# Back-edge weights summed per cell within each chunk of edges and written by plain transfers, and the matrix cleared after the input loads

## The diff under test

The preparation now loads the edges chunk by chunk, forms one key per edge (destination x 3125 + source) and turns both key and cell by TensorE. Per chunk, TensorE spreads the keys along a row, VectorE marks which pairs of edges have equal keys (and counts earlier equals of each edge), and TensorE sums the weights of equal edges. The first edge of a cell carries the sum to its cell, every other edge writes to a word of its own behind the matrix. So `back` is written, with no addition, by plain indirect transfers, still 392: 168, 168 and 56 beside the three stages. The first part waits for its chunks' sums. The first destinations, now one per chunk, go by DRAM into `first_i`. The clearing waits for the edge and node loads and copies a zeroed tile a fifth as wide five times per row.

```diff
-WAYS_B = 4
-NB = NT + WAYS_B
-STEPS_B = EC // WAYS_B
-HALF_B = 7
+NB = NT + (EC + 127) // 128
+BP = EC // 4
+HALF_B = 28
+DUMP = NT * 128 * NB * TN
...
-        back = dram("back", (NT * 128 * NB * TN, 1))
+        back = dram("back", (DUMP + EP, 1))
+        first_tab = dram("first_tab", (EC,), I32)
...
+                    act.wait_ge(s_in, 240)
+                    act.wait_ge(s_x, 16)
                     for k in range(NT):
-                        nc.scalar.dma_start(back[k * (128 * NB * TN):(k + 1) * (128 * NB * TN), :].rearrange("(p r) o -> p (r o)", p=128),
-                                            acc[:, 0:NB * TN]).then_inc(s_zero, 16)
+                        nc.scalar.dma_start(back[k * (128 * NB * TN):(k + 1) * (128 * NB * TN), :].rearrange("(p a r) o -> p a (r o)", p=128, a=5),
+                                            acc[:, 0:NB * TN // 5].unsqueeze(1).to_broadcast([128, 5, NB * TN // 5])).then_inc(s_zero, 16)
...
+        part1, part2, ROUNDS = 3, 6, EC // (2 * HALF_B)
+        def back_cells(block, scope, ready):
+            brow = sb("bk_row", [BP, 4 * CH * 4], F32, scope)
+            bd, bt, ba, be, bs, bk = (sb(k, [BP, 4 * CH], F32, scope) for k in ("bk_d", "bk_t", "bk_a", "bk_e", "bk_s", "bk_k"))
+            own, turn, firsts = (sb(k, [BP, 4], F32, scope) for k in ("bk_own", "bk_turn", "bk_firsts"))
+            firsts_i = sb("bk_firsts_i", [BP, 4], I32, scope)
+            key, cell, seen = (sb(k, [128, EC], F32, scope) for k in ("bk_key", "bk_cell", "bk_seen"))
+            dump = sb("bk_dump", [128, EC], F32, scope)
+            match = sb("bk_match", [128, 8, CH], F32, scope)
...
+                sp.dma_start(brow[:], rec_dst.rearrange("(i s) f -> i (s f)", s=4 * CH)).then_inc(s_row, 16)
...
+                c(g.memset(first_i[:], 0))
+                c(g.iota(dump[:], [[128, EC]], base=0, channel_multiplier=1, allow_small_or_imprecise_dtypes=True))
+                c(g.tensor_scalar(dump[:], dump[:], float(DUMP), None, ALU.add))
+                floor(turn[:], item_no[0:BP, :], 128, 0.498)
+                c(g.tensor_scalar(turn[:], turn[:], float(TN - 128 * row), None, ALU.mult))
+                c(g.tensor_scalar(own[:], item_no[0:BP, :], float(row), float(NT * TN), ALU.mult, ALU.add))
+                c(g.tensor_tensor(own[:], own[:], turn[:], ALU.add))
+                pool.wait_ge(s_row, 16)
...
+                c(g.tensor_scalar(bk[:], bd[:], float(N), None, ALU.mult))
+                c(g.tensor_tensor(bk[:], bk[:], bs[:], ALU.add))
...
+                pool.drain().then_inc(s_pre, 1)
+                pool.dma_start(first_tab.rearrange("(i q) -> i q", q=4), firsts_i[:]).then_inc(s_fi, 16)
+                pool.wait_ge(s_fi, 16)
+                for t in range(NB - NT):
+                    n = min(128, EC - t * 128)
+                    pool.dma_start(first_i[0:n, t:t + 1], first_tab[t * 128:t * 128 + n].rearrange("(p o) -> p o", o=1)).then_inc(s_fi, 16)
+                pool.wait_ge(s_fi, 16 + 16 * (NB - NT))
+            def vector(dve):
+                c = Chain(dve, sem("bk_vc"))
+                v = nc.vector
+                def by_chunk(t, b):
+                    return t[:].rearrange("e (i q) -> e q i", q=4), bank[b][:, 0:EC].rearrange("e (q i) -> e q i", q=4)
+                dve.sem_inc(s_match, 2)
+                dve.sem_inc(s_sums, 2)
+                dve.wait_ge(s_tr, 1)
+                v.tensor_copy(*by_chunk(key, 6)).then_inc(s_ev, 1)
+                v.tensor_copy(*by_chunk(cell, 7)).then_inc(s_ev, 1)
+                dve.wait_ge(s_tr, 2)
+                v.tensor_copy(*by_chunk(back_w, 6)).then_inc(s_ev, 1)
+                dve.wait_ge(s_ev, 3)
+                def matches(n, i):
+                    for b in range(2):
+                        at = n * 2 + b
+                        dve.wait_ge(s_rows, at + 1)
+                        dve.wait_ge(s_sums, at + 1)
+                        for k in range(4):
+                            j = n * 8 + (b * 4 + k)
+                            last = v.scalar_tensor_tensor(match[:, b * 4 + k, :], bank[6 + b][:, k * CH:(k + 1) * CH], key[:, bass.ds(j, 1)],
+                                                          upto[:], ALU.is_equal, ALU.mult, accum_out=seen[:, bass.ds(j, 1)])
+                        last.then_inc(s_match, 1)
+                for lo, hi in ((0, part1 * 2 * HALF_B), (part1 * 2 * HALF_B, EC)):
+                    with dve.Fori(lo // 8, hi // 8) as i:
+                        matches(i, i)
+                    dve.wait_ge(s_sums, hi // 4 + 2)
+                    c(v.tensor_copy(back_w[:, lo:hi], bank[1][:, lo:hi]))
+                    c(v.tensor_scalar(seen[:, lo:hi], seen[:, lo:hi], 1.0, None, ALU.is_equal))
+                    c(v.tensor_tensor(cell[:, lo:hi], cell[:, lo:hi], dump[:, lo:hi], ALU.subtract))
+                    c(v.tensor_tensor(cell[:, lo:hi], cell[:, lo:hi], seen[:, lo:hi], ALU.mult))
+                    c(v.tensor_tensor(back_at[:, lo:hi], cell[:, lo:hi], dump[:, lo:hi], ALU.add))
+                    dve.drain().then_inc(ready, 1)
+            def tensor(pe):
+                def by_part(t, b):
+                    for q in range(4):
+                        nc.tensor.transpose(bank[b][:, q * BP:(q + 1) * BP], t[:, q, :], ident[0:BP, 0:BP])
+                def rows(g, b):
+                    pe.wait_ge(s_match, g + 1)
+                    for k in range(4):
+                        last = nc.tensor.transpose(bank[6 + b][:, k * CH:(k + 1) * CH], key[:, g * 4 + k:g * 4 + k + 1].to_broadcast([128, CH]), ident[:])
+                    last.then_inc(s_rows, 1)
+                def sums(g, b):
+                    pe.wait_ge(s_match, g + 3)
+                    for k in range(4):
+                        j = g * 4 + k
+                        last = nc.tensor.matmul(bank[1][:, j:j + 1], match[:, b * 4 + k, :], back_w[:, j:j + 1], start=True, stop=True)
+                    last.then_inc(s_sums, 1)
+                pe.wait_ge(s_pre, 1)
+                by_part(chunks(bk), 6)
+                by_part(chunks(ba), 7)
+                pe.drain().then_inc(s_tr, 1)
+                pe.wait_ge(s_ev, 1)
+                by_part(f[:, :, :, 3], 6)
+                pe.drain().then_inc(s_tr, 1)
+                pe.wait_ge(s_ev, 3)
+                rows(0, 0)
+                for g in range(EC // 4):
+                    if g + 1 < EC // 4:
+                        rows(g + 1, (g + 1) % 2)
+                    sums(g, g % 2)
+            return vector, tensor
...
         def send_back(name, pool, first, last):
             s_stage, s_turn = sem(name + "_stage"), sem(name + "_turn")
-            s_sent = [sem(name + f"_sent{q}") for q in range(WAYS_B)]
-            at_flat = back_at[:].rearrange("p s q -> p (s q)")
-            w_flat = back_w[:].rearrange("p s q -> p (s q)")
-            wide = HALF_B * WAYS_B
-            def half(g, r, h, begin):
-                at = (g * 2 + h) * wide
-                nc.gpsimd.tensor_copy(stage_bp[:, h, :], at_flat[:, bass.ds(at, wide)]).then_inc(s_stage, 1)
-                nc.gpsimd.tensor_copy(stage_bw[:, h, :], w_flat[:, bass.ds(at, wide)]).then_inc(s_stage, 1)
+            s_free = [sem(name + f"_free{h}") for h in range(2)]
+            def half(g, r, h, first_use):
+                if not first_use:
+                    pool.wait_ge(s_free[h], r * (16 * HALF_B))
+                at = (g * 2 + h) * HALF_B
+                nc.gpsimd.tensor_copy(stage_bp[:, h, :], back_at[:, bass.ds(at, HALF_B)]).then_inc(s_stage, 1)
+                nc.gpsimd.tensor_copy(stage_bw[:, h, :], back_w[:, bass.ds(at, HALF_B)]).then_inc(s_stage, 1)
                 pool.wait_ge(s_stage, r * 4 + (2 * h + 2))
-                for s in range(HALF_B):
-                    for q in range(WAYS_B):
-                        k = s * WAYS_B + q
-                        if not (begin and h == 0 and s == 0):
-                            pool.wait_ge(s_sent[q], r * (32 * HALF_B) + 16 * (h * HALF_B + s))
-                        pool.sem_inc(s_turn, 1)
-                        nc.gpsimd.indirect_dma_start(back, bass.IndirectOffsetOnAxis(ap=stage_bp[:, h, k:k + 1], axis=0),
-                                                     stage_bw[:, h, k:k + 1], None, compute_op=ALU.add).then_inc(s_sent[q], 16)
+                pool.sem_inc(s_turn, 1)
+                for k in range(HALF_B):
+                    nc.gpsimd.indirect_dma_start(back, bass.IndirectOffsetOnAxis(ap=stage_bp[:, h, k:k + 1], axis=0),
+                                                 stage_bw[:, h, k:k + 1], None).then_inc(s_free[h], 16)
             for h in range(2):
                 half(first, 0, h, True)
-            with pool.Fori(1, last - first) as r:
-                for h in range(2):
-                    half(r + first, r, h, False)
-            for q in range(WAYS_B):
-                pool.wait_ge(s_sent[q], (last - first) * 32 * HALF_B)
+            if last - first > 1:
```

(79 more changed lines are left out.)

## What the kernel has to compute

```python
h = jnp.maximum(_layernorm(x), 0.0)
x = x + attention(h, src, dst)              # two layers, softmax over the edges of a destination
...
feat_out = h @ W_out + b_out
a_in  = segment_sum(feat_in[src] * iw[:, None], dst, num_segments=N)
a_out = segment_sum(feat_out[dst] * ow[:, None], src, num_segments=N)
xi = concatenate((a_in, a_out), axis=1) @ W_x2i + b_x2i
...                                         # sigmoid and tanh gates
```

## The kernel as it stood

| What | us |
|---|---|
| measured, median of 3 (2827.58 to 2830.51) | 2828.65 |
| profiled execution, its span | 2820.22, 2818.4 |
| GpSimd, transfers into `back` (L1251), 392 of them | 631.1 busy, 1610 ns mean |
| TensorE busy, VectorE busy | 1874.6, 1477.4 |
| opening stage | 0 to 159 |
| projection and softmax 1; last transfer into `back` beside it issued; first gather | 161 to 456; 439; 463.65 |
| projection and softmax 2; first gather after it | 994 to 1192; 1323.63 |
| batch normalisation, to the last store issued; first gather after it | 1850 to 1942; 2085.06 |

### One profiled run, no edit

The page is one execution under the profiler, slowest core; times in us unless marked ns, Lnnn a source line. Parts: engine busy times, 40 slices in busy tenths (PEclk is TensorE's granted clock), DMA queues, the critical chain, the costliest instruction groups (busy, mean ns, idle before and its releaser), DMA issues. The chain is left out here.

```text
span 2818.4 us, 41593 instructions
## 1 busy us (share of the span) xinstructions
PE 1874.6 (67%) x8329; PEld 1150.6 (41%) x8330; DVE 1477.4 (52%) x4260; ACT 485.9 (17%) x1904; POOL 1877.2 (67%) x1744
## 2 busy tenths in 40 slices
PE   0045763787777755401898988961029999999996
PEld 0034661333333335400333333331017777777762
DVE  3036997777777658701555555553014444444456
ACT  0031002555555540000000000010000000000014
POOL 0047885777777778887777777778866666666642
PEclk9996555766766685555655555565559999999999
DMA  9727962333333339622333333333235555555523
GB/s 394 321 68 133 157 113 42 106 104 104 106 105 105 104 51 247 136 0 21 104 105 105 104 105 105 105 55 46 0 98 186 181 167 166 179 178 179 182 84 116
DMA packets 185011, 349.93 MB, mean 124 GB/s; under 512 B 83803, under 2 KB 104467, under 8 KB 178570
## 3 DMA queue, kind: packets, MB, share of 16 engines
q0 software_dynamic: 117152, 165.48, 25.9%
q1 hardware_dynamic: 64218, 137.63, 16.1%
q10 hardware_dynamic: 3600, 46.40, 3.9%
HBM read 282.57 MB, written 66.82 MB: 124 GB/s over the span
## 5 line engine op out<-in xcount | busy, mean ns | idle before, releaser
L1020 POOL DMA_INDIRECT ag_rowb<-z_tab,ag_ixb x832 | 788.1, 947 | 285.8 <-issue 221.1
L1158 PE MATMUL bank<-ag_rowb,ag_selb 128*125 128x257 f32 (+1 forms) x1664 | 705.2, 522 | 377.5 <-DMA ag_rowb<-h_tab,ag_ixb 182.1
L1130 DVE TENSOR_TENSOR acc<-acc,bank 125x261 f32 (+2 forms) x1248 | 528.8, 424 | 508.2 <-PE bank L1158 503.8
L1251 POOL DMA_INDIRECT back<-stage_bw,stage_bp x392 | 631.1, 1610 | 129.4 <-issue 105.8
L1158 PEld LDWEIGHTS bank<-ag_rowb,ag_selb 128*125 128x125 f32 x1664 | 346.6, 240 | 730.7 <-DVE ag_selb L1110 292.4
L1020 POOL DMA_INDIRECT ag_rowb<-h_tab,ag_ixb x416 | 394.8, 949 | 235.2 <-PE bank L1158 122.2
L1162 PE MATMUL bank<-ag_scl,ag_selb 128*125 128x261 f32 x832 | 397.3, 586 | 139.3 <-ACT ag_scl L1040 74.4
L1600 PE MATMUL bank<-hb,base_block 125*125 125x257 f32 (+1 forms) x1450 | 372.8, 380 | 0.0
L1162 PEld LDWEIGHTS bank<-ag_scl,ag_selb 128*125 128x125 f32 x832 | 176.6, 260 | 359.5 <-issue 256.1
L1600 PEld LDWEIGHTS bank<-hb,base_block 125*125 125x125 f32 (+1 forms) x1450 | 271.5, 187 | 44.2
L1040 ACT ACTIVATE ag_scl<-ag_rowb,w_all 128x64 f32<-128x64 f32 x832 | 237.9, 333 | 0.0
(11 more groups left out here) (266 smaller groups left out, 1437.8 us busy)
## 6 DMA issues: line engine op xcount, KB each, us to landing
back<-acc ACTq DMA_DIRECT2D x25, 1812.5 KB, 45.2
base_block<-back SPq DMA_DIRECT2D x25, 1812.5 KB, 8.4
es_rows_l<-row_local SPq DMA_DIRECT2D x104, 256.0 KB
es_rows_o<-row_other SPq DMA_DIRECT2D x104, 256.0 KB
ag_rowb<-z_tab,ag_ixb POOLq DMA_INDIRECT x832, 2.7
ag_rowb<-h_tab,ag_ixb POOLq DMA_INDIRECT x416, 6.0
back<-stage_bw,stage_bp POOLq DMA_INDIRECT x392, 3.0
z_tab<-pr_res SPq DMA_DIRECT2D x50, 125.0 KB
```

What stands on the lines that cost most here:

```text
L1020: nc.gpsimd.indirect_dma_start(rows[:, k % RB, 0:D], None, table, bass.IndirectOffsetOnAxis(ap=ix[:, k:k + 1], axis=0)).then_inc(s_rows[k ...
L1130: nc.vector.tensor_tensor(o, o, bank[k % BANKS][0:TN, 0:W], ALU.add).then_inc(s_added, 1)
L1158: nc.tensor.matmul(o[:, 0:W], sel[:, k % RING, :], rows[:, k, 0:W], start=True, stop=True).then_inc(s_product, 1)
L1251: nc.gpsimd.indirect_dma_start(back, bass.IndirectOffsetOnAxis(ap=stage_bp[:, h, k:k + 1], axis=0), stage_bw[:, h, k:k + 1], None, compute ...
```

## Forecast, written ahead of the run

Transfers were taken to hold stages two and three, and the added first-stage work to lie wholly on the path: 105 and 130 us removed, about 192 added, net -43, about 2790; predicted 2795 us, range 2740 to 2895.

## On the chip

The edit cost 1.4% of the run time.

The changed kernel takes 2866.63 us, median of four runs (2865.64 to 2867.73), beside 2828.11 for the kernel before on the same chip, median of four: 1.4% slower, ratio 1.0140 with a 95% interval from 1.0128 to 1.0152. The profiled execution took 2866.42 us, its span is 2864.5.

A forecast was written before the change was run, and what follows sets the result against it.

The forecast's parts named there:

- The clearing: Opening stage: later clearing frees the weight load, but ScalarE still issues 46 MB in smaller pieces; zero, give or take 25 us.
- the loop's price per group: New loop before the first softmax: about 1.65 us per group of four chunks, four products bound by 0.21 us weight loads; 162 us.
- The clock: New loop on TensorE: the 1.65 us a group was given as the price at the full clock.
- The forecast of a slower end: New loop: TensorE gets half its clock, about 2.7 us a group, 265 us, time near 2890; chance of slower 0.36.
- Transfers without addition: GpSimd's transfers into the matrix: from 1.55 us to the gather's 0.95, with the same gap of 0.30.
- The second projection and softmax: Second stage: 168 transfers take 210 us in place of 321, ending near 1210; about 105 us go.
- The batch normalisation: Third stage: 56 transfers in place of 112, 70 us, so the table's store ends it; about 130 us go.
- The copies around the loop: First stage, the ends of the new loop: 8 us added.
- The longer preparation: First stage, ahead of the softmax: more GpSimd preparation and a store and reload of first destinations, about 22 us added.

## Afterwards

### Why the prediction was wrong

The forecast was about 2795 us, faster; the kernel took 2866.63, slower than the 2828.11 before.

**The main cause.** The loop that finds equal keys and sums their weights stands ahead of the first softmax on TensorE and VectorE, with nothing as long beside it, and takes 241.7 us; the cheaper transfers give back 95.8 and 125.2 us in the stages that they had held. With the loop left out, and the words of a transfer sent to places far apart, the kernel takes 2622.31 us, 244 less than with it, and 236.4 of that falls in the stretch that holds the loop. So nearly all of the loop is on the path, and it alone turns a gain of some 200 us into a loss.

**The step that failed: the loop's price per group.** The prediction put 1.65 us on a group of four chunks and 162 us on the loop's 98 groups; the trace has 2.45 and 241.7. It took the four products of a group as four weight loads of 0.21 us, from a row of the opening stage in which eight small products took 1.71 us. Those eight were records, and the source has four products there: a product of f32 is two records, each behind a load of its own, about 0.196 us from start to start. A group therefore has eight, 1.56 us, and not four, 0.84: that is 0.72 of the 0.80 us that were missing. The remaining 0.89 are the transposes, 0.22 each, the upper end of what was taken for them (0.1 to 0.22). The count could be read off before: the same source line executes a product four times there and the trace lists eight. That the number of records sets the price was tested: with one product of four columns a group, two records in place of eight, the kernel took 2759.96 us. With all eight, on the same chip and from the same start of the stage within 1 us, it took 2856.96 (with the old clearing put back), 97 us or 0.99 a group more.

**The clock.** The prediction called its prices those of the full clock, and the profile does list 1.00 for the opening stage. But the loop, at 0.50 from start to end, had the same 0.22 and 0.196 us, and with three products of 512 columns more in every group the clock was 1.00 and transposes and product records fell to 0.11 and 0.10. So the prices were those of half the clock under a wrong name, which left the forecast number as it was. The loop as it stands runs at 1.2 GHz, half of what TensorE can have; at 2.4 its work is 1.25 us a group. TensorE would then be near VectorE's four compares, which start 0.27 us apart, 1.09 a group; the kernel with six of eight product records dropped, with about 1.3 us of TensorE's work a group (0.89 and two records of 0.196), takes about 1.47 a group, bound in part by these compares. An estimate from it: at the full clock a group would take about 1.47 in place of 2.45 and the change would have been faster than before by some 60 us (2866.63 less 98 x 0.98, beside 2828.11). The forecast of a slower end named half the clock, 2.7 us a group, with 265 us for the loop and 2890 for the whole. It was given as the less likely case. The half clock came true and the number was near, but that was partly luck: it counted half as many product records, and it raised prices that were already those of half the clock, so the two errors cancelled in part.

**Busy is not the clock.** TensorE's records filled 50.00 of 50 us at 0.50, and still did so, at 0.50, with one product of 512 columns more in a group; with three they filled 50.00 again and the clock was 1.00. The Trainium skill, page "TensorE: Matmul & The Clock Gate", section "What's actually happening", says that the gate follows how busy the engine has been recently; in these traces the busy time of the profile's records does not tell which clock was granted.

**What held.** Transfers without addition take 0.96 us in place of 1.55 (forecast 0.95). The second projection and softmax gave 95.8 us (forecast about 105): its 168 transfers took 225 us with their refills rather than 210. The batch normalisation gave 125.2 (forecast about 130), and its end is now the table's store, as forecast. The copies around the loop took about 8 us (forecast 8). The longer preparation cost less than forecast: the index work ended 18.4 us later, but it had started 8.2 later, so it grew by 10.2 (forecast about 22). The loop, its copies, this growth and the later start add up to 268 us, against 266.7 that the first stretch lost.

**The clearing.** Forecast at zero, give or take 25 us; in the changed kernel's profile the next stage began 8.2 later (VectorE's first operation at 169.52 in place of 161.30). The weight load that had been held until 139 us was free at 34, but ScalarE issued the clearing from 40 to 157 and only then did its part of the stage. With the old clearing put back alone the kernel took 2856.96 us, and that stage began at 161.51; in three kernels with the late clearing on the same chip it began at 161.59 to 162.39. So the move cost between nothing and some 9 us.

### What to carry to other kernels

Before work is moved from a queue that runs beside a stage to the engines that end it, price one turn in instruction records, not in operations of the source: here twice the product records, with transposes at the upper end of their range, made 241.7 us out of 162. Ask too at which clock the price was measured: here it was half, and the loop had half. A price taken from a short burst is safe only if a second row of the same form, in a stretch whose clock is known, agrees with it. And when an experiment takes a stage's work out, keep the addresses of what remains like those of the kernel, or it measures them instead: with the words written side by side the kernel without the loop took 2797.18 us, and far apart 2622.31.

### What the runs showed of the hardware that was not expected

- 128 words of 4 bytes written side by side by a transfer slowed other transfers more than 128 words far apart: without the loop the kernel took 2797.18 us against 2622.31. Issue on GpSimd was the same (median 958 ns), but the 25 stores beside them on another queue took 148.41 us to issue against 50.06. Side by side, all 392 transfers also share one region of 50,176 words behind the matrix; whether the neighbours in a transfer or the small region does it, no run tells.
- A stretch with no gap on TensorE kept 0.50 of its clock for 240 us, and the loop kept it with one product of 512 columns more a group; with three more it had 1.00, and the kernel was 20 us faster than with one more (3010.12 against 3030.67, on different chips).
- The clock listed for the opening stage, 1.00, does not fit its prices: four transposes of 128 columns began 0.22 us apart there as in the loop at 0.50, and 0.11 apart at 1.00 with three products of 512 columns a group added.
- The same bytes issued in pieces a fifth as long (16,400 packets in place of 3,600) held the issuing engine, ScalarE, for 116.81 us in place of 72.14, and for 109.2 to 119.2 in the five other kernels that issue them so. The long pieces were issued from 4 us on, beside the input loads, the short ones from 40 us on; which of the two differences counts stays open.
